# Row maxima of a softmax carried to the shift row by DMA, with a reordered prologue, in a fused fp32 attention block on one core

**Profiler page.** One profiled execution on the slowest core, in us unless ns is written; L12 is line 12 of the kernel. 1 busy time (PEld: TensorE's weight loads), 2 busy tenths in 40 slices (PEclk: granted clock), 3 DMA queues, 4 the chain that ended last, 5 costly groups with the idle time before them and its releaser, 6 DMA issues. The chain is left out here.

```text
span 2031.6 us, 27706 instructions
## 1 busy us (share of the span) xinstructions
PE 1838.3 (90%) x9556; PEld 909.0 (45%) x9556; DVE 1150.5 (57%) x2619; ACT 1196.9 (59%) x1635; POOL 1007.9 (50%) x1011
## 2 busy tenths in 40 slices
PE   2799999989999889999999989999999999999962
PEld 1544454444644435454454435445464434444441
DVE  3345546655467564736547574755546665566454
ACT  2266756656566765666656665665656665666532
POOL 2055445455544554545635454554554555445633
PEclk8799999999999999999999999998999999999985
DMA  5010000000200000010200000000010000000000
GB/s 152 1 44 20 1 1 1 11 22 11 52 11 1 1 21 1 1 32 1 63 1 11 1 1 21 1 11 22 11 42 1 1 1 22 1 1 1 22 0 11
DMA packets 22876, 32.02 MB, mean 16 GB/s; under 512 B 2576, under 2 KB 16976, under 8 KB 22736
## 3 DMA queue, kind: packets, MB, share of 16 engines
q1 hardware_dynamic: 22736, 30.26, 5.3%
HBM read 13.48 MB, written 4.19 MB: 9 GB/s over the span
## 5 line engine op out<-in xcount | busy, mean ns | idle before, releaser
L1236 ACT ACTIVATE probs<-key_scores 128x1024 f32<-128x1024 f32 x512 | 524.2, 1024 | 524.0 <-PE key_scores L961 401.1
L1791 POOL TENSOR_TENSOR prob_sum<-prob_sum,probs 128x512 f32<-128x512 f32 x384 | 505.5, 1317 | 157.6 <-ACT probs L1236 129.4
L981 PE MATMUL attended<-probs,v_all 128*64 128x512 f32 x2048 | 566.2, 626 | 0.1
L1473 DVE CUSTOM_DVE_ANT_0 relu<-max_scores,relu 128x512 f32<-128x512 f32 x512 | 333.0, 688 | 382.1 <-PE max_scores L929 381.0
L961 PE MATMUL key_scores<-q_high,k_chain 64*128 64x512 f32 x2048 | 464.7, 450 | 38.4 <-ACT probs L1236 37.3
L961 PEld LDWEIGHTS key_scores<-q_high,k_chain 64*128 64x128 f32 x2048 | 194.4, 186 | 487.8 <-issue 239.3
L1220 ACT ACTIVATE relu<-max_scores 128x1024 f32<-128x1024 f32 x256 | 261.2, 1020 | 29.9 <-PE max_scores L929 29.6
L929 PE MATMUL max_scores<-k_max,q_high 64*128 64x512 f32 x1024 | 214.4, 414 | 38.7 <-DVE row_max L1473 37.1
L1787 POOL TENSOR_TENSOR prob_sum<-probs 128x512 f32<-128x512 f32 x64 | 83.2, 1299 | 311.9 <-PE misc L991 239.1
L1489 DVE TENSOR_TENSOR running_sum<-running_sum,probs 128x512 f32<-128x512 f32 x320 | 221.9, 693 | 16.0 <-ACT probs L1236 6.7
L961 PE MATMUL key_scores<-q_low,k_chain 64*128 64x512 f32 x1024 | 205.4, 397 | 0.0
(11 more groups left out here) (426 smaller groups left out, 2164.2 us busy)
## 6 DMA issues: line engine op xcount, KB each, us to landing
k_chain<-k_chain SPq DMA_DIRECT2D x32, 256.0 KB, 3.8
buf_a<-in_x SPq DMA_DIRECT2D x8, 512.0 KB, 5.0
k_max<-k_max SPq DMA_DIRECT2D x16, 256.0 KB, 3.5
x_in<-in_x SPq DMA_DIRECT2D x7, 512.0 KB, 4.0
out_x<-buf_b SPq DMA_DIRECT2D x7, 512.0 KB, 2.9
heads_out<-in_qkv_wT SPq DMA_DIRECT2D x1, 1536.0 KB, 8.3
wo<-in_o_wT SPq DMA_DIRECT2D x1, 1024.0 KB, 13.1
rows_sb<-in_rows SPq DMA_DIRECT2D x1, 646.0 KB, 10.8
```

Source lines behind the costliest of these rows:

```text
L981: tensor.matmul(attended[head * HD:(head + 1) * HD, :], v_all[:, kt, g * HD:(g + 1) * HD], prob_slot(u, kt, head), start=kt == 0, stop=kt ...
L1236: scalar.activation(probs[(u * KT + kt) % len(probs)][:, :, :], key_scores[:, :, :], ACT.Exp).then_inc(S["exp"])
L1473: vector.tensor_tensor_reduce(out=relu[:, head, :], in0=max_scores[:, head, :], in1=relu[:, head, :], scale=1.0, scalar=-3.4e38, op0=ALU.a ...
L1791: gpsimd.tensor_tensor(prob_sum[1][:, :], prob_sum[1][:, :], probabilities, ALU.add).then_inc(S["prob_sum1"])
```

**Starting point.**

| | before |
|---|---|
| median of 3 runs | 2030.53 us (2024.03 to 2031.12) |
| profiled execution: its own time, its span | 2033.37 us, 2031.6 us |
| TensorE (PE) matmul busy | 1838.3 us, 90% of the span |
| ScalarE (ACT), VectorE (DVE), GpSimd (POOL) busy | 1196.9, 1150.5, 1007.9 us |
| exponentials (one for each step) | 512 |
| PE busy in 200 to 400 us, in 30 to 50 us | 195.69 of 200 us, 0.58 of 20 us |
| granted TensorE clock, mean; 70 to 90 us | 0.957; 0.50 |

**Computes.**

```python
def _L0_attn_ref(hidden_states, scaling, qkv_w, qkv_b, o_w, o_b):
    qkv = hidden_states @ qkv_w.T + qkv_b
    xq, xk, xv = jnp.split(qkv, [H * D, H * D + KV * D], axis=-1)
    ...
    scale = R_SOFTPLUS_0 / jnp.sqrt(jnp.float32(D)) * jax.nn.softplus(scaling)
    xq = xq * scale[None, None, None, :]
    ...
    scores = jnp.einsum('bqhd,bkhd->bhqk', xq, xk)
    probs = jax.nn.softmax(scores.astype(jnp.float32), axis=-1).astype(xq.dtype)
    out = jnp.einsum('bhqk,bkhd->bqhd', probs, xv)
    return out.reshape(B, S, H * D) @ o_w.T + o_b
...
x = x + _L0_attn_ref(_layernorm(x), ...)
x = x + _L0_xattn_ref(_layernorm(x), ctx_1024, mask, ..., 16)
x = x + _L0_ffn_ref(_layernorm(x), ...)
```

**Modification.** The row maxima are stored as one value for each query and tile (`row_max` of 128 x 2 x 4). Two DMAs for each unit write them, 16 bytes from each partition, into a row of `shift_row` (now two buffers); the four transposes and the ScalarE copy are gone, the negation is in `shift_ones`, and the shift matmul reads the row with a step of four elements. The swap of `k_max` between partition halves is issued by itself, ahead of those of `k_chain`. The prologue scales and splits the first 256 query columns first, and the rest later; `wo` and the loads of the set-up come after the first keys; the first V projection starts at step -3, and the set-up at step 8. The waits and signals that are renamed with it are left out here.

```diff
-Q_AHEAD, MAX_AHEAD, SHIFT_AHEAD, PV_BEHIND, FINISH_BEHIND = 14, 11, 2, 2, 4
+Q_AHEAD, MAX_AHEAD, SHIFT_AHEAD, PV_BEHIND, FINISH_BEHIND = 14, 11, 4, 2, 4
...
     yield LATE
     plan.put("k_split", b, half, c)
     plan.put("k_diff", b, half, c)
+    if c:
+        plan.put("max_swap", b, half)
     yield LATE
     plan.put("k_high", b, half, c)
     yield LATE
...
 
 
 def shift(plan, u):
-    plan.put_in_bank("max_T", u)
-    yield LATE
     plan.put("max_rows", u)
+    yield
 
 
 def finish(plan, u):
...
-    for name in ("wq2", "wout2", "wkv", "ctxT", "mask", "sig", "cw1", "cw2"):
-        plan.put("load", name)
-    plan.put("table_zero")
-    for name in TABLE_PARTS:
-        plan.put("load", name)
-    yield LATE
     yield LATE
     plan.put("bq2")
...
 
 
 def prologue(plan):
-    for name in ("consts", "qkv_w", "columns", "setup_rows", "rows", "wo"):
+    for name in ("consts", "qkv_w", "columns", "setup_rows", "rows"):
         plan.put("load", name)
         if name == "consts":
             plan.put("load_x", 0)
             plan.put("load_x", 1)
     plan.put("ones")
     plan.put("minus_half")
-    first, second = x_prep(plan, 0), x_prep(plan, 1)
-    for generator, pieces in ((first, 4), (second, 2)):
-        for _ in range(pieces):
-            next(generator)
     plan.put("padding")
-    run(first)
+    plan.put("table_zero")
+    plan.put("x_stats", 0)
+    plan.put("x_norm", 0)
+    for c in range(KC):
+        plan.put_in_bank("x_T", 0, c)
+    plan.put("x_stats", 1)
+    for c in range(KC):
+        plan.put("x_split", 0, c)
+    plan.put("x_norm", 1)
     plan.put("split_k")
-    next(second)
-    plan.put("scale_q")
-    run(second)
-    plan.put("split_q")
+    for c in range(KC):
+        plan.put_in_bank("x_T", 1, c)
+        plan.put("x_split", 1, c)
+    plan.put("softplus")
+    plan.put("scale_q", 0)
+    plan.put("split_q", 0)
     for c in range(PER_BATCH):
         run(k_projection(plan, 0, 0, c))
+    plan.put("scale_q", 1)
+    plan.put("split_q", 1)
     plan.put("split_v")
+    for name in ("wkv", "ctxT", "mask", "sig", "wq2", "wout2", "cw1", "cw2", *TABLE_PARTS, "wo"):
+        plan.put("load", name)
 
 
 def work_at_steps():
...
     period = PAIRS * KT
-    for make, half, first in ((v_projection, 0, 0), (k_projection, 1, 4), (v_projection, 1, 8)):
+    for make, half, first in ((v_projection, 0, -3), (k_projection, 1, 2), (v_projection, 1, 6)):
         for c in range(PER_BATCH):
             at_step(first + c, "preps", make, 0, half, c)
-    at_step(-Q_AHEAD, "background", setup)
+    at_step(KT, "background", setup)
     for b in range(B - 1):
...
-        shift_row = sb("shift_row", [P, CH], F32R)
+        shift_row = [sb(f"shift_row{i}", [P, CH], F32R) for i in range(2)]
         shift_ones = sb("shift_ones", [P, P], F32R)
-        row_max = [sb(f"row_max{i}", [P, NT, HD + 1]) for i in range(2)]
+        row_max = [sb(f"row_max{i}", [P, 2, NT]) for i in range(2)]
         relu = sb("relu", [P, 2, 512])
...
+            def swap(buffer, *at, signal):
+                for here, there in ((0, HD), (HD, 0)):
+                    sync.dma_start(buffer[(slice(there, there + HD), 1, *at)].bitcast(F32),
+                                   buffer[(slice(here, here + HD), 0, *at)].bitcast(F32)).then_inc(S[signal], 16)
+
+            def max_swap(b, half):
+                sp.wait_ge(S["k_diff"], before("k_diff", "k_diff", b, half, 1) + 1)
+                sp.wait_ge(*after("k_full", "k_split", b, half, 1))
+                sp.wait_ge(*after("key_scores", "scores", last_unit(b, half), KT - 1))
+                swap(k_max, half, slice(0, SEQ), signal=f"max_swap{half}")
+
             def k_swap(b, half, c):
-                cols = slice(c * CH, (c + 1) * CH)
                 sp.wait_ge(*after("k_low", "k_low", b, half, c))
                 sp.wait_ge(*after("k_high", "k_high", b, half, c))
                 sp.wait_ge(*after("key_scores", "scores", last_unit(b, half), KT - 1))
-                for at, to in ((0, HD), (HD, 0)):
-                    if c:
-                        sync.dma_start(k_max[to:to + HD, 1, half, :].bitcast(F32),
-                                       k_max[at:at + HD, 0, half, :].bitcast(F32)).then_inc(S["k_swap"], 16)
-                    sync.dma_start(k_chain[to:to + HD, 1, :, half, cols].bitcast(F32),
-                                   k_chain[at:at + HD, 0, :, half, cols].bitcast(F32)).then_inc(S["k_swap"], 16)
-
-            stages = {"load": load, "load_x": load_x, "k_swap": k_swap, "residual": residual, "store": store}
+                swap(k_chain, slice(0, 2), half, slice(c * CH, (c + 1) * CH), signal=f"k_swap{half}")
+
+            def max_rows(u):
+                sp.wait_ge(*after("row_max", "max_s", u, NT - 1))
+                sp.wait_ge(*after("key_scores", "scores", u - 2, 0))
+                sp.wait_ge(*after("padding", "padding"))
+                for head in range(2):
+                    row = shift_row[u % 2][head * HD:head * HD + 1, :].bitcast(F32)
+                    sync.dma_start(row, row_max[u % 2][:, head, :]).then_inc(S["max_row"], 16)
+
+            stages = {"load": load, "load_x": load_x, "k_swap": k_swap, "max_rows": max_rows, "max_swap": max_swap, "residual": residual, "store": store}
...
-                pe.wait_ge(*after("weights_low", "split_q"))
+                pe.wait_ge(*after("weights_low", "split_q", p // 2 > 0))
-                pe.wait_ge(*after("k_swap", "k_swap", b, g // 2, 1))
+                pe.wait_ge(*after(f"max_swap{g // 2}", "max_swap", b, g // 2))
...
-
-            def max_T(u):
-                ps = bank("max_T", u)
-                pe.wait_ge(*after("row_max", "max_s", u, NT - 1))
-                pe.wait_ge(*after("padding", "padding"))
-                pe.wait_ge(*freed("max_T", u))
-                pe.wait_ge(*loaded("consts"))
-                for i in range(NT):
-                    done = tensor.transpose(ps[0:HD + 1, i * P:(i + 1) * P], row_max[u % 2][:, i, :], ident)
-                done.then_inc(S["max_T"])
...
-                pe.wait_ge(*after("k_swap", "k_swap", b, half, 1))
+                pe.wait_ge(*after(f"k_swap{half}", "k_swap", b, half, 1))
...
-                        tensor.matmul(key_scores[:, head, :], shift_ones[rows, :], shift_row[rows, :],
+                        tensor.matmul(key_scores[:, head, :], shift_ones[rows, :], shift_row[u % 2][rows, :].rearrange("k (p i) -> k i p", i=NT),
                                       start=False, stop=True, skip_group_check=True).then_inc(S["key_scores"])
...
-
-            def max_rows(u):
-                act.wait_ge(*after("max_T", "max_T", u))
-                act.wait_ge(*after("key_scores", "scores", u - 1, 0))
-                act.wait_ge(*after("padding", "padding"))
-                scalar.activation(shift_row[0:HD + 1, :], bank("max_T", u)[0:HD + 1, :], ACT.Copy,
-                                  scale=-1.0).then_inc(S["max_row"])
...
+            def q_columns(part):
+                return slice(0, 2 * P) if part == 0 else slice(2 * P, H * HD)
-            def split_q():
-                dve.wait_ge(*after("softplus", "scale_q"))
-                split_weights("split_q", wq_hl, 0)
+            def scale_q(part):
+                columns = q_columns(part)
+                wq = staged[:, :, columns].rearrange("p c (h d) -> p c h d", d=HD)
+                dve.wait_ge(*loaded("qkv_w"))
+                dve.wait_ge(*after("softplus", "softplus"))
+                vector.tensor_tensor(wq, wq, soft(1)[:, 0:HD].unsqueeze(1).unsqueeze(1).broadcast_to([P, KC, wq.shape[2], HD]),
+                                     ALU.mult).then_inc(S["scaled"])
+            def split_q(part):
+                columns = q_columns(part)
+                dve.wait_ge(*after("scaled", "scale_q", part))
+                split_weights(wq_hl[:, :, :, columns], columns.start, "split_q", part)
...
-                dve.wait_ge(*after("max_T", "max_T", u - 2))
-                dve.wait_ge(*after("padding", "padding"))
+                dve.wait_ge(*after("max_row", "max_rows", u - 2))
-                        accum_out=row_max[u % 2][:, i, HD * head:HD * head + 1]).then_inc(S["row_max"])
+                        accum_out=row_max[u % 2][:, head, i:i + 1]).then_inc(S["row_max"])
...
-                zeroed = [row_max[0][:, :, :], row_max[1][:, :, :], shift_row[:, :].bitcast(F32),
+                zeroed = [shift_row[0][:, :].bitcast(F32), shift_row[1][:, :].bitcast(F32),
-                    gpsimd.memset(shift_ones[row:row + 1, :].bitcast(F32), 1.0).then_inc(S["padding"])
+                    gpsimd.memset(shift_ones[row:row + 1, :].bitcast(F32), -1.0).then_inc(S["padding"])
```

More of the change, by code:

```diff
@@ L96 @@
 SIGNALS = {
-    "ones": {"ones": 1}, "minus_half": {"minus_half": 1}, "padding": {"padding": 7},
+    "ones": {"ones": 1}, "minus_half": {"minus_half": 1}, "padding": {"padding": 6},
     "x_stats": {"bn_stats": NT, "moments": NT, "var_eps": 2, "rstd": 2}, "x_norm": {"normed": NT},
```

(53 more changed lines are left out.)

**Predicted.** The prediction took TensorE to bound the steady part, but not the front. From 2030.5 us it took 21 us for the front and 31 for the transposes, and added 4 for the stepped read: 1982 us, between 1956 and 2016.

**After the run.** The edit saved 1.2% of the run time.

The kernel after takes 2002.13 us (median of 4, 1998.12 to 2007.98) beside 2030.82 us for the kernel before; the ratio is 0.9876 with a 95% interval of 0.9855 to 0.9896, 1.2% less. That lies within the range of the prediction (1956 to 2016 us). The gain is clear of the noise, but it is 29 us where 48 us (2.4%) were forecast. Beside the runs of the later experiments the same kernel took 2004.89 us (ratio 0.9892, 0.9874 to 0.9911). Executions of one kernel lie up to 14 us apart (2018.2 to 2032.2 us for the kernel before on one chip); the longer ones have the lower mean granted clock (0.958 beside 0.966), so one trace alone carries some us of chance, and the trace of the kernel before (2033.37 us) is of one of the longest.

What follows compares the result with a forecast made beforehand.

Steps and rivals of the forecast that it cites:

- Transposes, 31 us: Steady part: one unit's transposes of the row maxima hold TensorE 0.49 us; removing them from 64 units saves 31 us.
- the ScalarE copy by itself: Steady part: the ScalarE copy is off the path, so removing it brings nothing by itself.
- The stepped read, 4 us in the sum: Shift matmul reading with a 16-byte step: 15 us lost at half pace, 44 at a quarter; chance 40%, 4 us counted.
- the premise that what leaves TensorE's queue leaves the time: Steady part: TensorE is busy 195.69 of 200 us, so work removed from its queue shortens the kernel.
- The front, 21 us net: Start of the kernel: scores 27 us earlier, some 6 us returned by the set-up's matmuls, net 21 us less.
- the first scores 27 us earlier: Front: no 19.4 us wait, and VectorE splits the second chunk before scaling fewer queries; scores estimated 27 us earlier.
- 6 us given back by the set-up: Set-up's key and value matmuls come back later, in a stage that TensorE bounds, for some 6 us.
- The 19.4 us that TensorE waited for the set-up's loads: Front: the set-up's first matmul, queued ahead of the first maxima, waits 19.43 us for loads; moving the set-up removes this.
- The case of a slower kernel, rows that land late: Each unit's row lands after the shift matmul wants it: 1.5 us waiting in 64 units adds 96 us, for 2078 us.

**Why the prediction was right in direction and too large.**

**The main cause of the measured gain** is that TensorE no longer transposes the row maxima, and that its first scores come earlier; both were forecast. With the rows carried by DMA alone the kernel took 2016.1 us, beside 2026.7 us for the kernel before (0.5% less); with the new prologue alone 2023.3 us (0.2% less); with both 2002.1 us beside 2030.8 us. The traces keep the two apart: a unit (a pair of heads of one chunk, 64 in all) that nothing disturbs took 20.96 us before, 20.76 us with the rows alone and with both, and 20.95 us with the prologue alone, while the prologue alone brought the fourth unit forward by 7.6 us and the rows alone by 0.2 us. The two ratios multiplied give 0.992, the whole change 0.988 and, run a second time, 0.989. This difference of 6 to 10 us, about a third of the gain, stays open: single executions scatter by 10 us and more with the granted clock, and no run was made for it. In the traces no such difference stands out: the last unit started 19.8 us earlier with the rows alone and 9.4 us earlier with the prologue alone, and 25.6 and 33.2 us earlier in two traces of both.

**Transposes, 31 us: right as a price in the queue.** The forecast took 0.49 us for each of 64 units. A full unit took 20.96 us before; with the transposes gone and the new row read without a step it took 20.53 us, 0.43 us less. So TensorE sets the pace of such a unit, as the prediction said. That the ScalarE copy by itself brings nothing, as the prediction also said, was not tried alone.

**The stepped read, 4 us in the sum: mis-sized.** The prediction gave a slower read 40% and put 4 us. The read is slower: with a step of 16 bytes the matmul lasts 617 instead of 393 ns, and the pair holds TensorE 0.44 instead of 0.23 us, 0.21 x 64 = 13 us. That, and no DMA wait, is why a full unit gained 0.20 and not 0.43 us. But the price is not what a cure returns. Reading without the step gave 5 us (1999.7 beside 2004.9 us on one chip, intervals overlapping): each undisturbed unit was about 0.23 us shorter, and yet units 4 to 63 took 1691.8 us beside 1691.9, because the kernel spent more of them at half clock (12 steps instead of 6 in these traces; a mean clock of 0.952 instead of 0.959 over the executions). So the premise that what leaves TensorE's queue leaves the time holds within an undisturbed unit and not over the whole kernel. Why the clock fell more often stays open. That the queries be taken with a step instead, in the weight loads, gave nothing (2002.1 us): the loads went from 184 to 306 ns. The Trainium skill, "Advanced Engine Details and Errata", section "SBUF Cachelines", says that two hits on a 16-byte line are needed to hide the access. A step of 8 bytes has two, and was as slow (618 ns); the measurement decides.

**The front, 21 us net: too large by more than half, and the step that failed most.** The prediction had the first scores 27 us earlier, and 6 us given back by the set-up (the keys, values and signatures of the cross-attention, worked out once). They came 17 us earlier, and 8 us were back by the fourth unit: 9 us in the trace, and 3 to 5 us in the times with the prologue alone. Three things were missed.

- The 19.4 us that TensorE waited for the set-up's loads were not all the set-up's. The first pair for the maxima did run 19.4 us earlier (at 33.5 instead of 52.9 us), but in the kernel before the key swaps that it needs landed only at 44.0 us. Without the set-up it could have started some 9 us earlier; the other 10 us come from the swap for the maxima, issued earlier and waited for by itself, which landed at 32.8 us. That the forecast and the measured 19.4 us agree is luck, and no run took the set-up out alone.
- Behind that first pair the scores came no sooner: 31.9 us later, where it had been 29.5. TensorE worked little between the maxima, was granted half its clock in 50 to 70 us, and had two value projections of 5.4 us each to do ahead of the scores. Before there was one; the second was moved ahead by the change itself and had no term in the sum, though as work moved and not added it costs little (the second unit starts 17.8 us ahead). Matmuls that do nothing, put between the maxima, held the clock at 1.00 in 40 to 60 us and brought the first scores 4.5 us forward.
- The set-up was priced by its matmuls alone. Its VectorE chain came into units where GpSimd is busy: a subtraction that took 0.29 us at 64 us of the kernel before took 1.25 us, the chain 5.9 instead of 2.9 us, and TensorE waited 4.41 us for the maxima behind it. With the chain spread, one operation to a step, that unit took 22.56 instead of 30.05 us, nearly all of the 8 us.

With the set-up's matmuls between the first maxima and the chain spread, the kernel took 1988.2 us, beside 1999.3 us with the chain spread alone. The set-up did not need to come back as a cost: the front had TensorE time for it, and used it at a better clock (value projections at 2.9 us).

**The case of a slower kernel, rows that land late: did not happen.** The DMAs land in 2.0 us, and no wait of TensorE for them stands in the list of waits; four steps ahead are enough. The 96 us of that case never came near.

**What to carry to other kernels.**

Work that leaves the critical engine's queue pays its price there, but look at what it is replaced by: here a stepped operand took half of the gain back. A wait names what came last; look at what else would have held the same work before its whole length is counted as a gain. Work that must be done once belongs where the critical engine waits, not behind the first results; its small operations on another engine can hold that engine up more than its matmuls do. Where the clock falls behind waits, price a change by undisturbed units, and expect less of it in the whole.

**What the runs showed of the hardware that was not expected.**

- At the lower clock the step costs almost nothing: the first shift pair of the kernel after, in the front (granted clock 0.50), holds TensorE from 66.70 to 67.17 us, 0.47 us, and the unbroken pairs beside it 0.43 us. At full clock it is 0.44 and 0.23 us.
- A VectorE addition of 128x16 took 0.19 us with GpSimd idle and 1.20 us beside a GpSimd operation on two tiles in SBUF; three VectorE operations in a row ended 0.04 to 0.16 us behind the end of such an operation. The Trainium skill, "SBUF — State Buffer", section "Summary: rules for kernel authors", says that where VectorE has two SBUF inputs and the GpSimd operation reads SBUF, the second to issue is blocked until the first has finished; the trace agrees.
- A DMA of 128 pieces of 16 bytes (2 KB in all) into one partition's row landed in 2.0 us, faster than swaps of 256 KB (3.7 us); pieces of 8 bytes landed in 2.0 us too.
